# The halo scanned as a first element, x and the gate summed by TensorE, and the last experts' outputs summed in PSUM by halves

## The chip, the cores and the metric

The kernel runs on one core of a Trainium2 chip. The metric is the device time of one execution in microseconds; a comparison uses the median of several executions. The engines are named as in the profile: PE is TensorE (PEld are its weight loads), DVE is VectorE, ACT is ScalarE, POOL is GpSimd, SP is SyncE, which here only issues transfers.

## What is computed

Two layers with a residual each, on x (4 batches, 256 rows, 128 columns). The first aligns a context with the normalised x by dynamic time warping and adds up context rows along the cheapest path; the second is a mixture of eight experts behind a router.

```python
def _align_one(small, large):                 # small: context, large: layernorm(x), 256 rows each
    D = _pairwise_euclidean(small, large)
    R = _dtw_cost(D)                          # R[i,j] = D[i,j] + min(R[i-1,j], R[i,j-1], R[i-1,j-1])
    i_idx, j_idx, valid = _backtrack(R, T_small, T_large)
    contrib = small[i_idx] * valid[:, None]
    return zeros(T_large, d).at[j_idx].add(contrib)

x = x + tanh(g_xattn[0]) * align(ctx_1024, layernorm(x))
n = layernorm(x)
probs, k = softmax(n @ router_w.T), argmax(actor(n)) + 1     # actor: 50 hidden units, GELU, 6 outputs
for e in range(8):                            # 336 hidden units per expert
    y = (silu(n @ gate_w[e].T) * (n @ up_w[e].T)) @ down_w[e].T
    out += where(rank(probs) < k, probs, 0)[..., e] * y
x = x + tanh(g_ffn[0]) * out
```

## The kernel before, in words

Everything is written out by hand, one program per engine, with semaphores between them; nothing is reordered by a scheduler. An engine executes its rows in the order of the program.

**Distances and the sweep.** The cost matrix is swept from both ends at once, 128 rows from each, so there are 8 problems (4 batches, 2 directions). Each problem's 256 columns are cut into 8 lanes of 32 columns, and each of these 64 lanes has a partition of its own; a lane runs two steps behind its neighbour. There are 142 steps (`STEPS`), and each is three DVE instructions: L810 takes the minimum of up and diagonal into `mring`, L812 shuffles the neighbour lane's last column into column 0 of a later `ring` row (the halo, which is the "left" of the first column), and L818 scans the 32 columns with min and add, its start value read from that halo, one value per partition. `ring` and `mring` hold 32 steps; `Dk` holds the distances, laid out by step, and is loaded lane by lane (eight transfers, L465); step 2l waits for lane l. After every 8 steps (a group) PE forms the differences of the row to its neighbours (L1089, L1090), ACT takes their signs (L601), and SP stores them to DRAM. Between the groups PE and ACT also make the low parts of the weights (L1117, L1118, L614): a weight is kept as a high and a low part in a rounded format, and each product is three products.

**The path.** The halves of the path are joined (L826 to L842), labels are passed over 8 rows (L852 to L860), entries per block are looked up (L872), and DVE traces each of 8 rows in turn (L888, L893, L883). ACT copies a traced row into `path`, and PE multiplies it with the high and the low part of the context: per row four products, two for each half of the tokens (L1160, L1161), into banks 0 and 1. Ahead of the products stand 9 products of zeros (`warm_up`, L1051), and behind them 14 more.

**Residual and normalisation.** `residual(h)` (L902) makes x1 from the bank, the gate `tg` = tanh(g) and x. Then come the moments (L751, L755, L759), ACT's square root, the reciprocal, and the normalised tiles `xn` (L770); PE transposes them (L1170), ACT copies the high part (L685), DVE subtracts for the low part (L908), and after 8 further products of zeros PE begins the experts.

**The experts.** For each half h of the tokens 21 tiles of 128 hidden units pass (`gate_up(v)`, `down(v)`), v from 0 to 41: six PE products, SiLU on ACT, product on DVE (L978), high part on ACT (L709), low part on DVE (L992), three PE products. An expert of a half is a unit u, 16 in all. `scale(u)` (DVE, L1002) multiplies its output by the scores, POOL adds it to `acc` (L554). For the last half all units but the last are added by POOL; `acc` is then turned by PE (L1263) and x1 added by DVE (L1009, `finish(1)`), the last unit is turned on its own (L1269) and added (L1017, `finish_last`), and SP stores the half (L518).

Of the kernel before, what the change touches and what calls it, by code (L numbers as in the profile page):

```python
# [22 lines left out]
BATCH, ROWS, DIM = 4, 256, 128  # L23
EXPERTS, INNER, MAX_K, ACTOR = 8, 336, 6, 50
P = 128
# [48 lines left out]
PART_BANK, TURN_BANK = 7, 3  # L74
# [9 lines left out]
SCALE_FIRST = (0, UNITS - 3, UNITS - 2)  # L84
# [59 lines left out]
def v_part(h):  # L144

    if h == HALVES - 1:
        return V_TOTAL + 1
# [40 lines left out]
def build(nc, x_tok, ctx_t, ctx_blk, gates, w_gu, w_down, w_router, w_a1, b_a1, w_a2, b_a2,  # L188
# [4 lines left out]
    with ExitStack() as stack:  # L193
# [59 lines left out]
        Dk = sb("Dk", [P, LANE_COLS, STEPS])  # L253
        ring = sb("ring", [P, RING, LANE_COLS + 1])
        mring = sb("mring", [P, RING, LANE_COLS])
        minus = sb("minus", [P, P])
        minus_r = sb("minus_r", [P, P], F32R)
        K = sb("K", [P, STEPS + 2, LANE_COLS, 2], F16)
# [46 lines left out]
        scaled = sb("scaled", [P, 2, HALF_TOKENS])  # L305
# [7 lines left out]
        ring_clear = sem("ring_clear")  # L313
# [39 lines left out]
        acc_psum, partial_ready, last_psum, result_ready = map(sem, ("acc_psum", "partial_ready", "last_psum", "result_ready"))  # L353
# [31 lines left out]
        def lanes_load(lane):  # L385

            src = bass.AP(dist_dram.tensor, dist_at(0, lane * LANE_COLS, 0), [[D_PROBLEM, PROBLEMS], [P, LANE_COLS], [1, P]])
            return Dk[lane:P:SLOT, :, LAG * lane:LAG * lane + P], src
# [64 lines left out]
        def _(sp):  # L453
# [62 lines left out]
            for h in range(HALVES):  # L516
                sp.wait_ge(result_ready, h + 1)
                sp.dma_start(out[:, h], result[:, h * BATCH:(h + 1) * BATCH, :]).then_inc(out_done, 16)  # L518
            sp.wait_ge(out_done, 16 * HALVES)
# [3 lines left out]
        def _(pool):  # L523
# [3 lines left out]
            nc.gpsimd.memset(Dk[:], FAR).then_inc(cleared, 1)  # L527
# [11 lines left out]
            pool.wait_ge(x1_ready, HALVES)  # L539
            nc.gpsimd.memset(actor[32:ACTOR_PAD, :], 1.0).then_inc(actor_ones, 1)  # L540

            def add_term(n):
# [8 lines left out]
                else:  # L551
                    pool.wait_ge(scaled_ready, which + 1)
                    term = scaled[:, which % 2]
# [22 lines left out]
        def _(sc):  # L576
# [48 lines left out]
            for group in range(FIRST_TURN):  # L625
                sign_group(group)
                if group == 0:
                    sc.wait_ge(gate_psum, 1)
                    nc.scalar.activation(tg[:], bank[7][:, 0:2], ACT.Tanh).then_inc(gate_ready, 1)
                if group == 2:  # L630
                    sc.wait_ge(ctxb_in, 16)
                    sc.wait_ge(c32_in, 16)
                    nc.scalar.activation(ctx_part[:], ctxb[:], ACT.Copy).then_inc(ctx_hi_ready, 1)
# [77 lines left out]
            for v in range(V_TOTAL + 1):  # L711
# [15 lines left out]
                if v == 1:  # L727
# [7 lines left out]
                    nc.scalar.activation(prob[:], shifted[:], ACT.Exp).then_inc(exp_ready, 1)  # L735


        @block.vector
        def _(dve):
# [33 lines left out]
            nc.vector.memset(ring[:], FAR).then_inc(ring_clear, 1)  # L773
            dve.wait_ge(x_in, 16)
# [22 lines left out]

            mask = [QUAD - 1 if p % SLOT == 0 else p - 1 for p in range(QUAD)]

            def sweep_step(t):  # L800
# [4 lines left out]
                if t == 0:  # L805
                    dve.wait_ge(ring_clear, 1)
                    dve.wait_ge(c32_in, 16)
# [89 lines left out]
            dve.wait_ge(gate_ready, 1)  # L897

            def residual(h):
                tiles = slice(h * BATCH, (h + 1) * BATCH)  # L900
                dve.wait_ge(attn_psum, h + 1)
                nc.vector.scalar_tensor_tensor(out=x1[:, tiles, :], in0=bank[h][:].rearrange("p (b d) -> p b d", b=BATCH),  # L902
# [458 lines left out]
```

## Time and profile before

| | |
|---|---|
| median of 3 executions | 257.12 us (255.54 to 257.32) |
| the profiled execution | 254.41 us, of which its span is 252.4 us |
| DVE busy | 208.0 us (82% of the span), 877 instructions |
| PE busy | 200.7 us (79%), 841 records |
| ACT busy | 123.8 us (49%) |
| POOL busy | 36.8 us (15%) |
| mean granted clock of TensorE | 0.918 of full speed |

The span runs from the first instruction to the last; the execution's own time has 2.0 us around it. Busy shares are averages over stages that have different limits, so they don't say which engine bounds a stage; the chain of waits does.

### The profile page before, as it was taken

Reading aid. Unit: us, or ns where it says so; the run is one execution under the profiler, and the core shown is the slowest. Engines: PE = TensorE matmul, PEld = TensorE weight load, DVE = VectorE, ACT = ScalarE, POOL = GpSimd, SP = SyncE. Lnnn points to the kernel's source line nnn. Section 1 sums busy time; section 2 is a strip of 40 time slices with the busy share of each in tenths; the row PEclk is TensorE's granted clock in tenths of the full one; section 3 lists DMA queues with packets and bytes.
Section 4 is the critical chain, followed back from the end, with each engine's and each line's share of the span. In section 5 each row is a group of like instructions: output and inputs, shape, how many; then the busy total and the mean of one; then the engine's idle time right before and its main releaser. Section 6 shows DMA issues by size and latency. Waiting matters only on the chain.

```text
span 252.4 us, 3307 instructions
## 1 busy us (share of the span) xinstructions
PE 200.7 (79%) x841; PEld 139.9 (55%) x841; DVE 208.0 (82%) x877; ACT 123.8 (49%) x226; POOL 36.8 (15%) x29
## 2 busy tenths in 40 slices
PE   7940565675675777890789899999999899999974
PEld 2640443453453536650337457788787678878852
DVE  2873799998999999888789757868899998899974
ACT  3240053455766463396018379855554465555640
POOL 7000000000000000000920100003533040222322
PEclk9995559798699999999559999999999999999999
DMA  6045579621121112100000000041364140511101
GB/s 214 0 135 117 87 290 397 199 64 41 32 64 52 42 35 63 50 1 0 4 0 0 0 0 3 1 130 42 122 200 142 40 125 8 162 42 42 61 22 42
DMA packets 13749, 19.37 MB, mean 77 GB/s; under 512 B 1812, under 2 KB 9236, under 8 KB 13476
## 3 DMA queue, kind: packets, MB, share of 16 engines
q1 hardware_dynamic: 13556, 18.64, 24.0%
q10 hardware_dynamic: 176, 0.54, 0.6%
q8 instruction: 6, 0.10, 0.2%
q14 instruction: 11, 0.09, 0.1%
HBM read 15.27 MB, written 3.83 MB: 76 GB/s over the span
## 4 chain that ended last, share of the span: by engine, by line
DVE 43%; PE 42%; issue 4%; DMA 4%; ACT 2%; SPq 2%; POOLq 1%; ACTq 0%; DVEq 0%; POOL 0%
DVE ring L818 13%; PE bank L1177 9%; PE bank L1179 9%; PE bank L1178 9%; DVE ring L812 7%; DVE mring L810 7%; PE bank L1051 4%; DMA Dk<-dist_dram 3%; DVE act L978 3%; DVE act_lo L992 3%; DVE lab L860 2%; DVE junk L872 2%; DVE DT L795 2%; SPq L465 2%; PE bank L1160 1%
## 5 line engine op out<-in xcount | busy, mean ns | idle before, releaser
L1089 PE MATMUL bank<-ring,c 128*128 128x256 f32 (+2 forms) x80 | 27.9, 435 | 35.1 <-DVE ring L818 35.1
L818 DVE TENSOR_TENSOR_SCAN ring<-mring,ring,Dk 128x32 f32<-128x32 f32 x141 | 40.1, 284 | 1.7 <-DMA Dk<-dist_dram 1.6
L601 ACT ACTIVATE K<-bank,c 128x256 f16<-128x256 f32 (+2 forms) x40 | 17.6, 508 | 48.3 <-PE bank L1090 48.3
L703 ACT ACTIVATE silu<-bank 128x512 f32<-128x512 f32 x42 | 25.0, 599 | 33.1 <-PE bank L1179 33.1
L1089 PEld LDWEIGHTS bank<-ring,c 128*128 128x128 f32 x80 | 15.2, 214 | 45.3 <-DVE ring L818 31.7
L978 DVE TENSOR_TENSOR act<-silu,bank 128x512 f32<-128x512 f32 x42 | 28.7, 686 | 10.8 <-ACT silu L703 8.5
L992 DVE TENSOR_TENSOR act_lo<-act,act_hi 128x512 fp32r<-128x512 f32 x42 | 34.8, 830 | 0.2 <-ACT act_hi L709 0.2
L1177 PE MATMUL bank<-xT_hi,gu_hi 128*128 128x512 f32 x84 | 34.1, 407 | 0.8 <-DVE act L983 0.8
L1179 PE MATMUL bank<-xT_hi,gu_lo 128*128 128x512 f32 x84 | 33.4, 398 | 0.0
L1178 PE MATMUL bank<-xT_lo,gu_hi 128*128 128x512 f32 x84 | 33.2, 395 | 0.0
L810 DVE TENSOR_TENSOR mring<-ring 128x32 f32<-128x32 f32 x142 | 27.3, 192 | 5.9
L709 ACT ACTIVATE act_hi<-act 128x512 fp32r<-128x512 f32 x42 | 26.3, 626 | 5.7 <-DVE act L983 4.0
L554 POOL TENSOR_TENSOR acc<-acc,scaled 128x512 f32<-128x512 f32 x13 | 17.1, 1313 | 47.8 <-DVE scaled L1002 47.6
L812 DVE STREAM_SHUFFLE ring<-ring 128x1 f32<-128x1 f32 x142 | 21.5, 151 | 0.2 <-issue 0.2
L533 POOL TENSOR_TENSOR upsum<-upsum,c 128x2048 f16<-128x2048 f16 x1 | 4.0, 4047 | 114.2 <-DVE lab L860 114.2
L1051 PE MATMUL bank<-warm_in,warm_w 128*128 128x512 f16 x53 | 17.8, 505 | 2.7 <-POOL warm_w L525 1.5
L1177 PEld LDWEIGHTS bank<-xT_hi,gu_hi 128*128 128x128 f32 x84 | 15.8, 188 | 5.6 <-DVE act L983 1.9
L1177 PE MATMUL bank<-act_hi,dn_hi 128*128 128x512 f32 x42 | 16.9, 403 | 2.1 <-ACT act_hi L709 1.4
L1179 PEld LDWEIGHTS bank<-xT_hi,gu_lo 128*128 128x128 f32 x84 | 15.8, 188 | 4.0
L1178 PEld LDWEIGHTS bank<-xT_lo,gu_hi 128*128 128x128 f32 x84 | 15.8, 188 | 3.3
L1179 PE MATMUL bank<-act_hi,dn_lo 128*128 128x512 f32 x42 | 16.5, 393 | 0.0
L1178 PE MATMUL bank<-act_lo,dn_hi 128*128 128x512 f32 x42 | 16.5, 392 | 0.0
(164 smaller groups left out, 338.9 us busy)
## 6 DMA issues: line engine op xcount, KB each, us to landing
score_wide<-score_dram SPq DMA_DIRECT2D x16, 256.0 KB, 3.2
gu_w<-w_gu SPq DMA_DIRECT2D x1, 2688.0 KB, 11.6
sign_dram<-K SPq DMA_DIRECT2D x16, 128.0 KB, 1.7
dn_w<-w_down SPq DMA_DIRECT2D x1, 1344.0 KB, 15.9
score_mix<-score_dram SPq DMA_DIRECT2D x8, 160.0 KB, 3.3
dist_dram<-DT SPq DMA_DIRECT2D x4, 256.0 KB, 2.4
Dk<-dist_dram SPq DMA_DIRECT2D x8, 128.0 KB
masks<-sign_dram SPq DMA_DIRECT2D x15, 64.0 KB
```

What stands on the lines that cost most here:

```text
L703: nc.scalar.activation(silu[:, v % 2, :], bank[v % 2][:], ACT.Silu).then_inc(silu_ready, 1)
L709: nc.scalar.activation(act_hi[:, v % ACT_RING, :], act[:, v % 2, :], ACT.Copy).then_inc(act_hi_ready, 1)
L810: nc.vector.tensor_tensor(out=mring[:, u, :], in0=ring[:, before, 0:LANE_COLS], in1=ring[:, before, 1:LANE_COLS + 1], op=ALU.min).then_inc ...
L812: nc.vector.stream_shuffle(out=ring[:, (u + 1) % RING, 0:1], in_=ring[:, before, LANE_COLS:LANE_COLS + 1], mask=mask).then_inc(sweep, 1)
L818: nc.vector.tensor_tensor_scan(out=ring[:, u, 1:LANE_COLS + 1], data0=mring[:, u, :], data1=Dk[:, :, t], initial=halo, op0=ALU.min, op1=AL ...
L978: product = nc.vector.tensor_tensor(out=act[:, v % 2, :], in0=silu[:, v % 2, :], in1=bank[2 + v % 2][:], op=ALU.mult)
L992: nc.vector.tensor_tensor(**low_operands(v)).then_inc(act_lo_ready, 1)
L1051: last = mm(bank[at][:], warm_w[:], warm_in[:], start=True, stop=True)
L1089: mm(dst, ident, left, start=True, stop=False)
L1177: mm(dst, w_hi, a_hi, start=start, stop=False)
L1178: mm(dst, w_hi, a_lo, start=False, stop=False)
L1179: return mm(dst, w_lo, a_hi, start=False, stop=stop)
```

## The change

**In the sweep** the shuffle writes the halo into a new column 0 of `mring` instead of `ring`, and `Dk` gets a column of zeros ahead of its 32. The scan runs over 33 elements: the first is min(`FAR`, halo) + 0, which is the halo, and so the start value is the constant `FAR`. Two small memsets and a one-column copy stand ahead of the sweep.

**In the path products** the gate is folded into the context: ACT scales `ctx_part` by `tg`, and the identity that takes part in its low half is scaled as well (`gate_ident`). Two full-precision products of the identity with x open the sums in banks 4 and 5, so that these end as x1; the 9 zero products ahead become 5. `residual` is gone: moments and `xn` are read from the banks, and `keep_sum` copies x1 out later. POOL's memset of `actor` now waits for `xn` instead of x1. The first tile of the experts takes its products with the high part first.

**At the end** `scaled` has three slots, and POOL adds no unit after 12. PE sums x1, `acc` and the units 13, 14 and 15 in banks 0 and 2 by products with the identity; unit 15 is scaled, summed, copied and stored in two halves of the columns, the second store issued by ACT.

```diff
-SCALE_FIRST = (0, UNITS - 3, UNITS - 2)
+SCALE_FIRST = (0, UNITS - 3)
...
-    return 0 < u % EXPERTS and u < UNITS - 1
+    return 0 < u % EXPERTS and u < UNITS - 3
...
+            sc.wait_ge(result_ready, 3)
+            sc.dma_start(out[:, 1, 2:4], result[:, BATCH + 2:TILES, :]).then_inc(out_done, 16)
...
+            nc.vector.memset(Dk[:, 0, :], 0.0).then_inc(ring_clear, 1)
+            nc.vector.memset(mring[:, 0, 0:1], FAR).then_inc(ring_clear, 1)
...
+            nc.vector.tensor_copy(ring[:, RING - 1, 0:1], c32[:, C_FIRST:C_FIRST + 1]).then_inc(corner_ready, 1)
...
-                nc.vector.tensor_tensor(out=mring[:, u, :], in0=ring[:, before, 0:LANE_COLS],
+                nc.vector.tensor_tensor(out=mring[:, u, 1:LANE_COLS + 1], in0=ring[:, before, 0:LANE_COLS],
                                         in1=ring[:, before, 1:LANE_COLS + 1], op=ALU.min).then_inc(sweep, 1)
-                nc.vector.stream_shuffle(out=ring[:, (u + 1) % RING, 0:1], in_=ring[:, before, LANE_COLS:LANE_COLS + 1],
+                nc.vector.stream_shuffle(out=mring[:, (u + 1) % RING, 0:1], in_=ring[:, before, LANE_COLS:LANE_COLS + 1],
                                          mask=mask).then_inc(sweep, 1)
...
-                halo = c32[:, C_FIRST:C_FIRST + 1] if t == 0 else ring[:, u, 0:1]
-                nc.vector.tensor_tensor_scan(out=ring[:, u, 1:LANE_COLS + 1], data0=mring[:, u, :],
-                                             data1=Dk[:, :, t], initial=halo, op0=ALU.min, op1=ALU.add)\
+                nc.vector.tensor_tensor_scan(out=ring[:, u, :], data0=mring[:, u, :],
+                                             data1=Dk[:, :, t], initial=FAR, op0=ALU.min, op1=ALU.add)\
...
+            def scale_last(side):
...
+                nc.vector.tensor_tensor(out=scaled[:, u % SCALED_RING, own], in0=bank[DOWN_BANKS[u % 3]][:, own],
+                                        in1=score_wide[:, u % WIDE_RING, own], op=ALU.mult).then_inc(scaled_ready, 1)
...
+            for h in range(HALVES):
+                mm(bank[SUM_BANKS[h]][:], ident, x[:, h * BATCH:(h + 1) * BATCH].rearrange("p b d -> p (b d)"), start=True, stop=False)
+            warm_up(5, 7)
...
+            def turn_into(term, batches=range(BATCH), stop=False):
+
+                for b in batches:
+                    last = mm(out_at(b), term[:, b * P:(b + 1) * P], ident, start=False, stop=(stop and b % 2 == 1))
+                return last
...
+                if v == V_TOTAL - 1:
+                    pe.wait_ge(acc_ready, len(ADDS))
+                    pe.wait_ge(act_ready, V_TOTAL - 1)
+                    for side in range(2):
+                        mm(bank[2 * side][:, 0:2 * P], ident, x1[:, BATCH + 2 * side:BATCH + 2 * side + 2].rearrange("p b d -> p (b d)"),
+                           start=True, stop=False)
+                    turn_into(acc[:, 1])
+                    pe.wait_ge(scaled_ready, UNITS - 2)
+                    turn_into(scaled[:, (UNITS - 3) % SCALED_RING])
+            pe.wait_ge(scaled_ready, UNITS - 1)
+            turn_into(scaled[:, (UNITS - 2) % SCALED_RING])
+            for side in range(2):
+                pe.wait_ge(scaled_ready, UNITS + side)
+                turn_into(scaled[:, (UNITS - 1) % SCALED_RING], (2 * side, 2 * side + 1), True).then_inc(last_psum, 1)
```

DVE's rows from the first sum to the low part of the first half, before (L902 residual, L751 to L759 moments, L770 normalised tiles, L908 low part):

```order
L902 SCALAR_TENSOR_TENSOR x<-bank,tg,x 128x512 [waits attn_psum,gate_ready]
L751 BN_STATS stats<-x 128x6 [waits x1_ready]
L751 BN_STATS stats<-x 128x6 x3
L755 BN_AGGR mv<-stats 128x2 [waits dve_step]
...
L902 SCALAR_TENSOR_TENSOR x<-bank,tg,x 128x512 [waits attn_psum]
L764 RECIPROCAL rstd<-std 128x4 [waits std2_ready]
L770 TENSOR_SCALAR xn<-x,mv,rstd 128x128 [waits dve_step]
L770 TENSOR_SCALAR xn<-x,mv,rstd 128x128 x3
L751 BN_STATS stats<-x 128x6 [waits x1_ready]
...
L759 TENSOR_SCALAR var<-mv 128x4 [waits dve_step]
L908 TENSOR_TENSOR xT_lo<-bank,xT_hi 128x512 [waits xT_hi_ready]
```

The same stretch after the change (L923 to L933 moments, L939 normalised tiles, L913 low part, L908 `keep_sum`):

```order
L923 BN_STATS stats<-bank 128x6 [waits attn_psum]
L923 BN_STATS stats<-bank 128x6 x3
...
L937 RECIPROCAL rstd<-std 128x4 [waits std2_ready,dve_step]
L939 TENSOR_SCALAR xn<-bank,mv,rstd 128x128 [waits dve_step]
L939 TENSOR_SCALAR xn<-bank,mv,rstd 128x128 x3
L923 BN_STATS stats<-bank 128x6 x3
L913 TENSOR_TENSOR xT_lo<-bank,xT_hi 128x512 [waits xT_hi_ready,dve_step]
L929 BN_AGGR mv<-stats 128x2 x4
...
L908 COPY x<-bank 128x512 [waits xn2_ready]
L913 TENSOR_TENSOR xT_lo<-bank,xT_hi 128x512 [waits xT_hi_ready]
L908 COPY x<-bank 128x512
```

Both residuals are gone from the front, the statistics and the tiles read the bank, the first low part stands ahead of the second half's L929, and the two copies stand behind the normalised tiles.

PE's rows between the last entry and the path products, before (L1150 is the entry's product, L1051 the zero products, L1160 the first path product):

```order
L1150 MATMUL bank<-entry,c 128x16 [waits gate_ready,entries_ready]
L1051 MATMUL bank<-warm_in,warm_w 128x512 x9
L1160 MATMUL bank<-ctx_hi,path 128x512 [waits path_ready,ctx_lo_ready,ctx_hi_ready]
L1161 MATMUL bank<-ctx_lo,path 128x512
L1160 MATMUL bank<-ctx_hi,path 128x512
```

After (L1195 is the entry's product, L1198 the two with x, L1207 the first path product):

```order
L1195 MATMUL bank<-entry,c 128x16 [waits gate_ready,entries_ready]
L1198 MATMUL bank<-x,c 128x512 x2
L1095 MATMUL bank<-warm_in,warm_w 128x512 x5
L1207 MATMUL bank<-ctx_hi,path 128x512 [waits path_ready,ctx_lo_ready,ctx_hi_ready]
L1208 MATMUL bank<-ctx_lo,path 128x512
```

Two products with x stand where four of the zero products stood.

PE's last rows before, from the last tile's gate and up products (L1179) to the end (L1177 to L1179 with `act` are down products):

```order
L1179 MATMUL bank<-xT_hi,gu_lo 128x512
L1177 MATMUL bank<-act_hi,dn_hi 128x512 [waits act_lo_ready,act_hi_ready]
...
L1177 MATMUL bank<-act_hi,dn_hi 128x512 [waits scaled_ready,act_lo_ready,act_hi_ready]
...
L1177 MATMUL bank<-act_hi,dn_hi 128x512 [waits act_lo_ready,act_hi_ready]
...
L1263 MATMUL bank<-c,acc 128x128 [waits acc_ready]
L1263 MATMUL bank<-c,acc 128x128 x3
L1269 MATMUL bank<-c,scaled 128x128 [waits act_ready,scaled_ready]
L1269 MATMUL bank<-c,scaled 128x128 x3
```

And after (L1336 is x1 into the banks, L1301 `turn_into`):

```order
L1226 MATMUL bank<-act_hi,dn_lo 128x512
L1336 MATMUL bank<-x,c 128x256 [waits act_ready,acc_ready]
L1336 MATMUL bank<-x,c 128x256
L1301 MATMUL bank<-c,acc 128x128 x4
L1301 MATMUL bank<-c,scaled 128x128 [waits scaled_ready]
L1301 MATMUL bank<-c,scaled 128x128 x3
L1224 MATMUL bank<-act_hi,dn_hi 128x512 [waits scaled_ready,act_lo_ready,act_hi_ready]
...
L1301 MATMUL bank<-c,scaled 128x128 [waits scaled_ready]
L1301 MATMUL bank<-c,scaled 128x128 x3
L1301 MATMUL bank<-c,scaled 128x128 [waits scaled_ready]
L1301 MATMUL bank<-c,scaled 128x128
```

Ten products of the sum now stand ahead of the last two `down`, eight behind them; before there were eight transposes, all behind.

## Rows read from the trace of the kernel before

**Rows 1.** The page's chain that ended last: shares of the span by line.

```profile
DVE ring L818 13%; PE bank L1177 9%; PE bank L1179 9%; PE bank L1178 9%; DVE ring L812 7%; DVE mring L810 7%; PE bank L1051 4%; DMA Dk<-dist_dram 3%; DVE act L978 3%; DVE act_lo L992 3%; DVE lab L860 2%; DVE junk L872 2%; DVE DT L795 2%; SPq L465 2%; PE bank L1160 1%
```

**Rows 2.** Windows, the sweep's stretch: busy of PE, PEld, DVE, ACT, POOL; clock.

```profile
31.05:103.20 72.15, 49.02 (x189) 33.38 (x188) 66.42 (x518) 37.62 (x71) 0.00 (x0) 0.89 0.33 114
```

**Rows 3.** Timeline of DVE, one step: start, length in us, what.

```profile
78.79 0.20 DVE L810 TENSOR_TENSOR mring<-ring 128x32 f32<-128x32 f32 x1
...
79.02 0.28 DVE L818 TENSOR_TENSOR_SCAN ring<-mring,ring,Dk 128x32 f32<-128x32 f32 x1
```

**Rows 4.** Timeline of DVE, the scans of steps 12 and 14 (lanes 6 and 7).

```profile
31.05 0.29 DVE L818 TENSOR_TENSOR_SCAN ring<-mring,ring,Dk 128x32 f32<-128x32 f32 x1 [0.35 <-DMA Dk<-dist_dram]
...
32.21 0.28 DVE L818 TENSOR_TENSOR_SCAN ring<-mring,ring,Dk 128x32 f32<-128x32 f32 x1
```

**Rows 5.** Groups by line and form: count, busy us, mean ns of one, idle before.

```profile
L818 DVE TENSOR_TENSOR_SCAN ring<-mring,ring,Dk 128x32 f32<-128x32 f32 x141 | 40.1, 284 | 1.7 <-DMA Dk<-dist_dram 1.6
...
L978 DVE TENSOR_TENSOR act<-silu,bank 128x512 f32<-128x512 f32 x42 | 28.7, 686 | 10.8 <-ACT silu L703 8.5
...
L860 DVE TENSOR_TENSOR_SCAN lab<-signs,lab_e 128x256 f16<-128x256 f16 x8 | 5.5, 694 | 0.3
...
L902 DVE SCALAR_TENSOR_TENSOR x<-bank,tg,x 128x512 f32<-128x512 f32 x2 | 1.5, 748 | 1.8 <-PE bank L1161 1.8
...
L945 DVE TENSOR_TENSOR pair<-logit 128x512 f32<-128x512 f32 x1 | 0.7, 684 | 0.0
```

**Rows 6.** Timeline of PE, a group's first differences in the sweep.

```profile
77.72 0.70 PE L1089 MATMUL bank<-ring,c 128*128 128x256 f32 x2 [1.36 <-DVE ring L818]
```

**Rows 7.** Windows of PE: length, busy (count), granted clock, then DMA.

```profile
6.00:9.00 3.00, 3.00 (x10) 1.00 0.00 0
...
131.50:132.30 0.80, 0.80 (x3) 0.50 0.00 0
...
132.70:133.50 0.80, 0.80 (x5) 1.00 0.00 0
```

**Rows 8.** The chain in order of time, three stretches: start, us, what (xcount).

```profile
6.98 3.43 PE bank L1061 x8
...
11.68 1.03 PE bank L1074 x8
...
129.53 3.53 PE bank L1051 x9
...
139.77 0.23 PE bank L1160
```

**Rows 9.** Timeline, from the first residual to the experts' first tiles.

```profile
140.34 0.75 DVE L902 SCALAR_TENSOR_TENSOR x<-bank,tg,x 128x512 f32<-128x512 f32 x1 [1.85 <-PE bank L1161]
...
143.32 0.94 POOL L540 MEMSET actor<- 32x1024 f32 x1 [15.46 <-DVE x L902]
143.38 1.54 DVE L770 TENSOR_SCALAR xn<-x,mv,rstd 128x128 f32<-128x128 f32 x4
...
145.14 1.89 PE L1051 MATMUL bank<-warm_in,warm_w 128*128 128x512 f16 x8
...
146.97 0.50 PE L1177 MATMUL bank<-xT_hi,gu_hi 128*128 128x512 f32 x1
...
147.56 1.28 ACT L695 ACT_TABLE_LOAD   x1
...
149.12 0.60 ACT L685 ACTIVATE xT_hi<-bank 128x512 fp32r<-128x512 f32 x1
```

**Rows 10.** Timeline of the end.

```profile
243.71 0.40 PE L1179 MATMUL bank<-act_hi,dn_lo 128*128 128x512 f32 x1
...
245.47 0.47 PE L1177 MATMUL bank<-act_hi,dn_hi 128*128 128x512 f32 x1 [1.36 <-ACT act_hi L709]
...
247.69 0.69 DVE L1002 TENSOR_TENSOR scaled<-bank,score_wide 128x512 f32<-128x512 f32 x1 [1.11 <-PE bank L1179]
...
249.97 0.34 SPq L518 DMA_DIRECT2D out<-result  x1
```

More of the change, by code:

```diff
@@ L514, in _ @@
                     mix_load(v)
[L516 to L519, printed above, removed]
+            sp.wait_ge(result_ready, 1)
+            sp.dma_start(out[:, 0], result[:, 0:BATCH, :]).then_inc(out_done, 16)
+            sp.wait_ge(result_ready, 2)
+            sp.dma_start(out[:, 1, 0:2], result[:, BATCH:BATCH + 2, :]).then_inc(out_done, 16)
+            sp.wait_ge(out_done, 16 * 3)
         @block.gpsimd
@@ L552, in add_term @@
                     pool.wait_ge(scaled_ready, which + 1)
[L553 removed]
+                    term = scaled[:, which % SCALED_RING]
                 nc.gpsimd.tensor_tensor(out=acc[:, h], in0=acc[:, h], in1=term, op=ALU.add).then_inc(acc_ready, 1)
@@ L629, in _ @@
                     nc.scalar.activation(tg[:], bank[7][:, 0:2], ACT.Tanh).then_inc(gate_ready, 1)
+                    sc.wait_ge(gate_ready, 1)
+                    nc.scalar.activation(gate_ident[:], ident, ACT.Copy, scale=tg[:, 0:1]).then_inc(gate_ready, 1)
                 if group == 2:
@@ L632, in _ @@
                     sc.wait_ge(c32_in, 16)
-                    nc.scalar.activation(ctx_part[:], ctxb[:], ACT.Copy).then_inc(ctx_hi_ready, 1)
+                    nc.scalar.activation(ctx_part[:], ctxb[:], ACT.Copy, scale=tg[:, 0:1]).then_inc(ctx_hi_ready, 1)
                     sc.wait_ge(ctx_hi_ready, 1)
@@ L895, in _, with keep_sum @@
             path_row(0)
[L897 to L902, printed above, removed]
-                                               scalar=tg[:, 0:1], in1=x[:, tiles, :], op0=ALU.mult, op1=ALU.add)\
+            def keep_sum(h):
+                nc.vector.tensor_copy(x1[:, h * BATCH:(h + 1) * BATCH], bank[SUM_BANKS[h]][:].rearrange("p (b d) -> p b d", b=BATCH))\
                     .then_inc(x1_ready, 1)
@@ L1034, in _ @@
                     scores()
-                for u in range(UNITS):
+                for u in range(UNITS - 1):
                     if v == v_scale(u) and u not in SCALE_FIRST:
                         scale(u)
-                for h in range(HALVES):
-                    if v == v_part(h) + 1:
-                        finish(h)
-            finish_last()
+                if v == v_part(0) + 1:
+                    finish(0)
+            for side in range(2):
+                scale_last(side)
+            for side in range(2):
+                finish_last(side)
         @block.tensor
@@ L1105, in context_low @@
                 pe.wait_ge(ctx_hi_ready, 1)
+                pe.wait_ge(gate_ready, 2)
                 for half in range(2):
                     rows = slice(half * 4, half * 4 + 4)
-                    mm(bank[6 + half][:], ident, ctxb[:, rows].rearrange("p r d -> p (r d)"), start=True, stop=False)
+                    mm(bank[6 + half][:], gate_ident[:], ctxb[:, rows].rearrange("p r d -> p (r d)"), start=True, stop=False)
                     mm(bank[6 + half][:], minus_r[:], ctx_part[:, rows].rearrange("p r d -> p (r d)"), start=False, stop=True)\
@@ L1185, in gate_up @@
                 if v % V_HALF == 0:
+                    pe.wait_ge(xT_hi_ready, h + 1)
+                if v == V_HALF:
                     pe.wait_ge(xT_lo_ready, h + 1)
-                    pe.wait_ge(xT_hi_ready, h + 1)
                 tok = slice(h * 512, (h + 1) * 512)
+                if v == 0:
+                    for part in range(2):
+                        mm(bank[2 * part][:], gu_hi[:, w, part], xT_hi[:, tok], start=True, stop=False)
+                        mm(bank[2 * part][:], gu_lo[:, w, part], xT_hi[:, tok], start=False, stop=False)
+                    pe.wait_ge(xT_lo_ready, 1)
+                    for part in range(2):
+                        last = mm(bank[2 * part][:], gu_hi[:, w, part], xT_lo[:, tok], start=False, stop=True)
+                    last.then_inc(gu_psum, 1)
+                    return
                 for part in range(2):
```

119 lines of the change are left out of this document (73 added, 46 removed).

## The prediction

> **What bounds the kernel now.** I read the chain of waits first, then the windows by stage, then the timeline of the stages that the change touches, and last the groups by form for prices. The chain's largest lines are the three rows of a sweep step, 13, 7 and 7% [rows 1], and the experts' products on PE, 27% together. In the sweep DVE is busy for 66.42 of 72.15 us, PE for 49.02 and ACT for 37.62 [rows 2]. The 130 scans of that stretch make 0.555 us a step. The minimum starts 0.23 before the next scan [rows 3], so some 0.32 of a step is the scan with what follows it, and every step waits for its scan to end. The first 14 steps go by the lanes' transfers: step 12 waits 0.35 for its lane, step 14 starts at 32.21, which is 1.16 after step 12 and so 0.05 over two steps [rows 3, 4]. Its lane too has only just come. Behind the sweep come stages that change nothing here, then the path products, where PE is full and the next stage waits for its last product [rows 8, 9], then the normalisation, a chain through DVE, ACT and PE, then the experts, bound by PE, and an end in which each engine waits for another [rows 10].
>
> **The sweep.** The scan loses a start value that is read per partition and gains one element. Nothing in the trace scans f32 from a constant, so I bound the price. L860 scans 256 elements from a constant in 694 ns, L818 scans 32 from a read value in 284 [rows 5]. An operation with such a read value on 512 columns takes 748 (L902), one without 686 (L978): 62 more, though L902 also does two operations for one. With 58 for the read value, 284 leaves 226 for 32 elements, and the line through 694 at 256 has a slope of 2.1 ns an element. So 33 elements take 228, which saves 56 ns a step. The bounds: the read value costs nothing, since a scan could have a fixed part of its own (then 2 ns a step are lost), or all of 62 (60 saved). I take 56, as the row with the same kind of operand stands near its end. The next minimum waits for the scan's end, so the whole of it shows. Steps 0 to 13 save nothing, as the lanes' transfers come at the same times. **128 steps by 56 ns are 7.2 us** (7.7 at 60 ns, minus 0.3 for no saving).
>
> What hides the rest of this part: the memsets and the corner's copy stand ahead of the first lane, in time in which DVE waits; `gate_ident` and the scaled `ctx_part` go on ACT, which is busy for half of the sweep. PE must still keep up. A group of 8 steps takes 4.44 now, and PE waits 1.36 of it [rows 6], so it has 3.09 of work, in a group that also makes a low part of a weight. The group becomes 4.0: PE keeps 0.9. Stages behind the sweep move by 7.2 as a whole.
>
> **The path products.** Ahead of them PE executed 9 zero products from 129.53, nearly all at a granted clock of 0.50 (1.2 GHz); the clock was 1.00 (2.4 GHz) from 132.7 [rows 7, 8]. A zero product takes 0.43 at the lower level and 0.21 to 0.24 at the upper one (8 in 1.89 [rows 9]). A product with x is full precision: four such in 3.43 at clock 1.00 [rows 7, 8], so 0.86, and 1.71 at the lower level. Two take the 3.4 us in which 8 zero products stood, then 5 zero products follow at the upper level, 1.1. The first path product starts near 133.85 instead of 132.7. A path product takes 0.23 [rows 8], so 32 take 7.4 of the 7.8 us from there to 140.5, and DVE waits for the last one [rows 9]: PE works off a queue and can make good only some 0.3. **Loss 0.8**, if the clock rises at the same point. At the upper level throughout the two and the five take 2.8, less than now, and the loss is minus 0.1; each us that the clock rises later costs half a us more.
>
> **The normalisation.** Two residuals, 0.75 each, leave DVE's path to `xn`; POOL's memset no longer falls on the tiles (four took 1.54 with it beside them [rows 9]), and now falls on `keep_sum`, for which nobody waits within 1 us. The second residual and some 0.5 of the first would show: the first half's `xn` would be ready 1.3 sooner. But PE's zero products stand in line: 14, then the four transposes, then 8, so its first expert product comes about 1.2 sooner, not more. What comes last next is ACT: it loads a table of 1.28 ahead of the second half's high part [rows 9], and that load follows the second root and the whole copy of the first half, which by the row order come 0.8 sooner. So SiLU, the router and the experts start 0.8 sooner. **Gain 0.8** (0.3 if the table load waits behind a late second half, 1.2 if PE decides). With the loss ahead this stage nets 0.0, from minus 1.3 to plus 0.5 in time.
>
> Statistics and tiles now read the banks. I take no price for that: L978, with an operand in PSUM, takes 686, L945, with both in SBUF, 684 [rows 5]. The bound is 64 ns an operation, if the whole by which L902 is longer than L945 were the bank's; eight operations of a half would then be 0.5. The Trainium skill (VectorE: DVE Perf Modes, the section on the TRN2 errata) has a table in which a DVE operation from PSUM has a fixed part of 120 cycles against 58 from SBUF. By that rule, as an estimate from this page, a half would cost 0.5 more; the pair of rows above does not agree with it.
>
> **The experts.** `scaled` with three slots removes a wait that never showed, POOL loses two adds at the very end. Nothing.
>
> **The end.** The last `down` group but two leaves PE free at 243.94 (0.23 after its last start); the next waits for ACT and DVE until 245.47 [rows 10]. Into that gap go two products of 256 columns and eight of 128, at 0.43 and 0.215 by the 0.86 of 512 (four of 128 took 1.03 up to the last result [rows 8]): 2.6 us, so `down` for the last two tiles starts at 246.6, 1.1 later, and the last ends at 248.2, 0.5 later than now (DVE begins to scale behind it at 247.69). Then unit 15 is scaled by halves, 0.43 each by half of the columns of 0.69; PE is busy with unit 14 until 248.9, adds a half in 0.5, DVE copies it in 0.43, then the second: its store is issued at about 250.4, not 249.97. POOL's last two adds, `finish(1)` and the addition in `finish_last` are gone, but unit 15's own chain stays. The store now takes 2.43 from issue to the span's end (252.4); half the bytes take between 1.2 and 2.4, and I take 2.0, as most of so small a transfer is not bytes. **Net 0.0** (minus 0.8 to plus 0.4).
>
> **The sum.** Minus 7.2, with 0.0 and 0.0: the profiled execution's 254.41 would be 247.2. It lies 2.7 below the median of the runs, in a spread of 1.8; I take the saving off the median: 257.12 minus 7.2 is **249.9**.
>
> **Rivals.**
> *The start value costs nothing.* The scan's 284 then is its own fixed part. For it: no f32 scan from a constant in the trace. Against: 694 for 8 times as many elements, and the 62 of L902. Price: no 7.2, and 0.3 lost: 257.4. 5%.
> *The clock is already up, or rises sooner, at the path products.* Stages come 7.2 earlier, so the rise may fall elsewhere. Loss minus 0.1, not 0.8: 249.0. 14%.
> *The clock rises later there.* Three us later cost 1.5: 251.4. 12%.
> *Banks are dearer to read.* At 64 ns an operation the second half's 0.5 lengthens the way to the high part, of which the table load hides 0.2; PE's zero products hide the first half's: 250.2. Against it: 686 and 684. 4%. The Trainium skill (VectorE: DVE Perf Modes, the section on the TRN2 errata) would have this one.
> *TensorE becomes the bound of the sweep.* At 0.50 a group's work doubles to 6.2, against 4.0 for the steps. Each of the six groups with weight parts would then fall 2.2 us behind. DVE would wait for ring rows, and the last signs would come late by what PE owes. All six owe 13 us: 263. It decides at 7.2 owed, that is, when the clock stays at the lower level in more than three of the six. Against: a mean of 0.89 in the sweep [rows 2]. 2%. This is the slower case.
>
> **How the numbers follow.** The forecast has 63%. A measurement of this kernel tells some 1%, 2.6 us, from no change. Faster by over 1%: all but the first and the last rival, 0.93; within 1%: 0.05; slower: 0.02. The range takes in the early and the late clock, the scan's 60 ns, the end's bounds, and a us of spread in the median: 247.5 to 252.2.
>
> **What would show it.** L818's successor near 228 ns with a step of 0.50, and the sweep's end near 96; the first path product some 4.4 us after the first product with x; PE without idle time up to the last path product; the experts' first product 1 us nearer to that one than now; at the end PE busy without a gap from the last gate product to `down`, and a last store about 0.5 later against it. I am wrong if the scan keeps 280, if a wait on PE's differences grows in the sweep, or if the path products run at 0.50.

## The result, and the profile after

The first comparison has the kernel after at 247.12 us (median of four executions, 246.45 to 247.21) and the kernel before at 256.33 (four, 255.37 to 257.32): a ratio of 0.9635, with an interval of 0.9584 to 0.9685. The profiled executions take 247.21 after and 254.41 before, spans of 245.3 and 252.4. I had predicted 249.9, from 247.5 to 252.2; the time is 0.4 below that range. The direction and the mechanism held, the forecast time did not. The ratios leave out executions disturbed by a lower clock, but the profile of an experiment can show one, and where it does the text says so.

The sweep's groups by form (count, busy us, mean ns of one, idle before), which answer to [rows 5]:

```profile
L828 DVE TENSOR_TENSOR_SCAN ring<-mring,Dk 128x33 f32<-128x33 f32 x142 | 32.2, 227 | 8.0 <-DMA Dk<-dist_dram 7.6 <-DVE mring L823 0.2
L821 DVE TENSOR_TENSOR mring<-ring 128x32 f32<-128x32 f32 x142 | 27.4, 193 | 5.9
...
L870 DVE TENSOR_TENSOR_SCAN lab<-signs,lab_e 128x256 f16<-128x256 f16 x8 | 5.5, 693 | 0.3
```

The scan fell from 284 ns to 227 with an element more, and the minimum beside it is as before. On the timeline of DVE (start, length, what) the steps 12 and 14 and the last one, against [rows 3, 4]:

```profile
31.11 0.23 DVE L828 TENSOR_TENSOR_SCAN ring<-mring,Dk 128x33 f32<-128x33 f32 x1 [0.42 <-DMA Dk<-dist_dram]
...
32.15 0.23 DVE L828 TENSOR_TENSOR_SCAN ring<-mring,Dk 128x33 f32<-128x33 f32 x1
...
78.50 0.23 DVE L828 TENSOR_TENSOR_SCAN ring<-mring,Dk 128x33 f32<-128x33 f32 x1
...
78.99 0.23 DVE L828 TENSOR_TENSOR_SCAN ring<-mring,Dk 128x33 f32<-128x33 f32 x1
...
95.40 0.23 DVE L828 TENSOR_TENSOR_SCAN ring<-mring,Dk 128x33 f32<-128x33 f32 x1
```

Step 14 comes at 32.15, against 32.21: as far as there the lanes' transfers set the time in both kernels. From there a step takes 0.49, or 0.498 in the mean of the 127 steps up to the last, whose scan ends at 95.63, against 103.17. TensorE keeps up, as its windows over the sweep show (us, then busy of PE, PEld, DVE, ACT, POOL, granted clock), against [rows 2], and as PE's wait for a group's last scan, 0.89, shows against the 1.36 of [rows 6]:

```profile
31.05:95.65 64.60, 45.98 (x189) 31.62 (x188) 58.89 (x518) 38.10 (x72) 0.00 (x0) 0.93 0.37 127
...
76.83 0.70 PE L1133 MATMUL bank<-ring,c 128*128 128x256 f32 x2 [0.89 <-DVE ring L828]
```

The timeline from the entry product over the path products to the experts, of after, which answers to [rows 8, 9]:

```profile
121.59 0.60 PE L1195 MATMUL bank<-entry,c 8*128 8x16 f32 x2 [1.05 <-DVE junk L882]
...
122.12 3.42 PE L1198 MATMUL bank<-x,c 128*128 128x512 f32 x4
...
125.37 1.24 PE L1095 MATMUL bank<-warm_in,warm_w 128*128 128x512 f16 x5
...
126.27 0.58 PE L1207 MATMUL bank<-ctx_hi,path 128*128 128x512 f32 x1
...
133.66 0.40 PE L1208 MATMUL bank<-ctx_lo,path 128*128 128x512 f32 x1
...
135.69 1.36 DVE L939 TENSOR_SCALAR xn<-bank,mv,rstd 128x128 f32<-128x128 f32 x4
...
137.36 1.89 PE L1095 MATMUL bank<-warm_in,warm_w 128*128 128x512 f16 x8
...
138.90 0.59 PE L1239 MATMUL bank<-xT_hi,gu_hi 128*128 128x512 f32 x1
...
139.48 0.20 ACT L685 ACTIVATE std<-var 128x4 f32<-128x4 f32 x1 [1.32 <-DVE var L933]
139.59 0.58 ACT L693 ACTIVATE xT<-bank 128x512 f32<-128x512 f32 x1
...
140.19 1.28 ACT L699 ACT_TABLE_LOAD   x1
...
141.78 0.60 ACT L689 ACTIVATE xT_hi<-bank 128x512 fp32r<-128x512 f32 x1
...
146.97 0.48 PE L1224 MATMUL bank<-xT_hi,gu_hi 128*128 128x512 f32 x1
```

The products with x fill the 3.4 us in which zero products stood, nearly all at the lower clock; the five zero products behind them run at the upper one. From there PE has no gap up to the last path product. ACT's table load stands between the second root with the whole copy and the second half's high part. The same points of before, as far as they were not shown (entry product, last path product, third expert tile):

```profile
128.93 0.60 PE L1150 MATMUL bank<-entry,c 8*128 8x16 f32 x2 [1.04 <-DVE junk L872]
...
140.30 0.40 PE L1161 MATMUL bank<-ctx_lo,path 128*128 128x512 f32 x1
...
154.29 0.47 PE L1177 MATMUL bank<-xT_hi,gu_hi 128*128 128x512 f32 x1
```

The end of after, which answers to [rows 10]:

```profile
236.35 0.40 PE L1226 MATMUL bank<-act_hi,dn_lo 128*128 128x512 f32 x1
...
236.59 1.02 PE L1336 MATMUL bank<-x,c 128*128 128x256 f32 x4
...
239.16 0.48 PE L1224 MATMUL bank<-act_hi,dn_hi 128*128 128x512 f32 x1
...
240.84 0.75 DVE L1052 TENSOR_TENSOR scaled<-bank,score_wide 128x256 f32<-128x256 f32 x2 [1.38 <-PE bank L1226]
...
242.17 0.87 DVE L1059 COPY result<-bank 128x256 f32<-128x256 f32 x2 [0.58 <-PE bank L1301]
242.62 0.34 SPq L520 DMA_DIRECT2D out<-result  x1
...
243.07 0.35 ACTq L741 DMA_DIRECT2D out<-result  x1
```

PE now works through the gap that it had, so the last `down` tiles start 2.8 behind 236.35 instead of 1.8 behind 243.71. From these starts the span can be cut into stages (us, by subtraction):

| from the point before, to | before | after | moved | predicted |
|---|---|---|---|---|
| end of the last scan | 103.17 | 95.63 | -7.54 | -7.2 |
| entry product | 25.76 | 25.96 | +0.20 | 0 |
| last path product | 11.37 | 12.07 | +0.70 | +0.8 |
| third expert tile | 13.99 | 13.31 | -0.68 | -0.8 |
| last product ahead of the last two `down` | 89.42 | 89.38 | -0.04 | 0 |
| end of the span | 8.69 | 8.95 | +0.26 | 0.0 |
| sum | 252.40 | 245.30 | -7.10 | -7.2 |

Stage by stage the forecast came within 0.35. That the sums differ by only 0.1 is partly luck: the sweep saved 0.34 more than forecast, and the other stages together came out 0.44 longer. What was off is the number from which the saving was taken.

### The profile page after: what moved, and what is told of

It reads as the page before. It is cut to its first block, busy times and chain, and to the rows that moved or that the text cites. A ratio compares the mean times of both kernels' runs of the same rounds, so it can differ in the third digit from the quotient of the medians.

```text
span 245.3 us, 3366 instructions
## 1 busy us (share of the span) xinstructions
PE 200.9 (82%) x869; PEld 142.7 (58%) x869; DVE 199.8 (81%) x881; ACT 124.2 (51%) x227; POOL 33.9 (14%) x27
## 4 chain that ended last, share of the span: by engine, by line
PE 48%; DVE 38%; DMA 4%; issue 4%; SPq 2%; ACT 2%; ACTq 0%; DVEq 0%; POOL 0%; POOLq 0%
DVE ring L828 10%; PE bank L1224 9%; PE bank L1226 9%; PE bank L1225 9%; DVE mring L823 7%; DVE mring L821 6%; PE bank L1095 5%; DMA Dk<-dist_dram 3%; DVE act_lo L1025 3%; DVE act L1011 2%; DVE lab L870 2%; DVE junk L882 2%; DVE DT L803 2%; SPq L466 2%; PE bank L1207 2%
## 5 line engine op out<-in xcount | busy, mean ns | idle before, releaser
L1133 PE MATMUL bank<-ring,c 128*128 128x256 f32 (+2 forms) x80 | 26.7, 418 | 30.8 <-DVE ring L828 30.8
L828 DVE TENSOR_TENSOR_SCAN ring<-mring,Dk 128x33 f32<-128x33 f32 x142 | 32.2, 227 | 8.0 <-DMA Dk<-dist_dram 7.6
L1133 PEld LDWEIGHTS bank<-ring,c 128*128 128x128 f32 x80 | 14.5, 206 | 40.7 <-DVE ring L828 27.1
L1224 PE MATMUL bank<-xT_hi,gu_hi 128*128 128x512 f32 x82 | 33.2, 405 | 0.8 <-DVE act L1016 0.8
L1226 PE MATMUL bank<-xT_hi,gu_lo 128*128 128x512 f32 x82 | 32.6, 398 | 0.0
L1225 PE MATMUL bank<-xT_lo,gu_hi 128*128 128x512 f32 x82 | 32.3, 394 | 0.0
L823 DVE STREAM_SHUFFLE mring<-ring 128x1 f32<-128x1 f32 x142 | 21.5, 151 | 0.0
L556 POOL TENSOR_TENSOR acc<-acc,scaled 128x512 f32<-128x512 f32 x11 | 14.2, 1293 | 43.2 <-DVE scaled L1035 43.1
L1095 PE MATMUL bank<-warm_in,warm_w 128*128 128x512 f16 x49 | 15.1, 469 | 2.7 <-POOL warm_w L527 1.5
```

The costliest lines, as they stand in the source:

```text
L823: nc.vector.stream_shuffle(out=mring[:, (u + 1) % RING, 0:1], in_=ring[:, before, LANE_COLS:LANE_COLS + 1], mask=mask).then_inc(sweep, 1)
L828: nc.vector.tensor_tensor_scan(out=ring[:, u, :], data0=mring[:, u, :], data1=Dk[:, :, t], initial=FAR, op0=ALU.min, op1=ALU.add)\
L1095: last = mm(bank[at][:], warm_w[:], warm_in[:], start=True, stop=True)
L1133: mm(dst, ident, left, start=True, stop=False)
L1224: mm(dst, w_hi, a_hi, start=start, stop=False)
L1225: mm(dst, w_hi, a_lo, start=False, stop=False)
```

## Experiments: which part saves, and what the base is

Theory A: the sweep saves all of it, in every execution, the other parts net to little, and 257.12 was too high as a base. Theory B, the rival: ordinary executions of before lose some 2 us that the profiled one did not, and the change removes these as well. Four kernels ran together, with 29 executions of before among them (median 254.75).

**before_again**, with no edit.

> The kernel before once more, unchanged. The profiled execution of the first look took 254.41 and the others 255.4 to 257.3. If that difference is scatter of every execution (theory A: the saving is the sweep's 7.2 in all of them, and the base was read too high), the times of these runs lie on both sides of 255.5 and the profile shows the stages of the first look shifted as wholes. If ordinary executions hold some 2 us that the first profiled one did not have (theory B), the times lie at 256 to 257, with one stage longer by 2 us: a lower clock in the path products or ahead of them, or longer waits for lanes.

It took 255.09 in the median of 13 executions (253.64 to 259.43), 0.998 of before (0.995 to 1.002). Its profiled execution took 259.43, with a span of 257.0. Every stage up to the third expert tile is that of the first profile within 0.25, but the stage behind it took 94.0 instead of 89.4. The windows there, of this run:

```profile
152.00:154.00 2.00, 2.00 (x13) 1.16 (x12) 1.58 (x3) 1.72 (x3) 0.00 (x0) 1.00 0.00 0
154.00:156.00 2.00, 2.00 (x10) 1.68 (x10) 1.41 (x5) 1.97 (x4) 0.00 (x0) 0.69 0.00 0
156.00:164.00 8.00, 8.00 (x27) 6.56 (x27) 4.50 (x14) 4.27 (x7) 0.00 (x0) 0.50 0.01 2
```

Behind the router's products, PE stayed busy but the granted clock fell from 1.00 to 0.50 (1.2 GHz), where the first profile has 1.00 in every such window. So executions of one kernel differ by what the clock does.

**sweep_alone**: of the change, the sweep's part only.

```diff
...
-nc.vector.tensor_tensor_scan(out=ring[:, u, 1:LANE_COLS + 1], data0=mring[:, u, :],
-                             data1=Dk[:, :, t], initial=halo, op0=ALU.min, op1=ALU.add)
+nc.vector.tensor_tensor_scan(out=ring[:, u, :], data0=mring[:, u, :],
+                             data1=Dk[:, :, t], initial=FAR, op0=ALU.min, op1=ALU.add)
...
```

> The kernel before with the sweep's part of the change alone. Both theories have a scan of 227 ns and a step of 0.49, and the sweep's end near 95.6. Theory A: 7.2 to 7.5 below the kernel before on the same chip (near 249). Theory B: the same profile, but only if the lost 2 us lie in the sweep does the time fall by 9; if they lie behind it, it falls by 7.2 and scatters as widely as before (2 us).

It took 247.21 against 254.75: minus 7.5, a ratio of 0.967 (0.963 to 0.972). The scan takes 227 ns, the sweep ends at 95.65, and the stages behind it are those of before: 11.17 to the last path product, 13.98 to the third expert tile, 8.75 at the end. This part alone reaches the time of the whole change.

**rest_alone**: the kernel after with the sweep of before.

```diff
...
-nc.vector.tensor_tensor_scan(out=ring[:, u, :], data0=mring[:, u, :],
-                             data1=Dk[:, :, t], initial=FAR, op0=ALU.min, op1=ALU.add)
+nc.vector.tensor_tensor_scan(out=ring[:, u, 1:LANE_COLS + 1], data0=mring[:, u, :],
+                             data1=Dk[:, :, t], initial=halo, op0=ALU.min, op1=ALU.add)
...
```

> The kernel after with the sweep of the kernel before: path products, normalisation and end are the changed ones. Theory A: within 0.5 us of the kernel before (path +0.7, normalisation -0.8, end +0.3). Theory B: 2 us faster than the median of the kernel before, and little scatter, because the parts behind the sweep remove what ordinary executions lose. The profile should show the scan at 284 ns and the sweep's end near 103.

It took 255.04 (12 executions, 253.57 to 258.01), 0.999 of before (0.995 to 1.002): no change, and no less scatter. Theory B, which had 2 us here, falls. Its profile is of a disturbed execution, 258.01. The last four stages read 12.12, 13.30, 89.3 and 8.87, like those of after; the disturbance lies ahead of them. The clock was at 0.50 from about 102.9 to 109.7, at the sweep's end, and the way from the last scan to the entry product took 28.93 instead of 25.76:

```profile
104.00:106.00 2.00, 2.00 (x19) 1.68 (x18) 0.79 (x3) 0.66 (x2) 0.00 (x0) 0.50 0.11 32
```

So a fall of the clock can cost 3.2 there too, and it need not show in the mean: this execution's mean granted clock, 0.927, is higher than the 0.918 of the first profile.

**read_value**: in the kernel after, only the kind of the start value.

```diff
...
+nc.vector.memset(far_col[:], FAR).then_inc(ring_clear, 1)
...
-data1=Dk[:, :, t], initial=FAR, op0=ALU.min, op1=ALU.add)
+data1=Dk[:, :, t], initial=far_col[:, 0:1], op0=ALU.min, op1=ALU.add)
```

> The kernel after, with the scan's constant start value replaced by a column that holds the same number, read per partition; the scan keeps its 33 elements. If the read start value is what cost 56 ns (the forecast), the scan takes 286 ns, the step 0.55, the sweep ends near 103 and the time is 7.3 us above the kernel after, about 254.4. If the saving came from elsewhere (the shape of the scan, where it writes its first element), the scan stays near 228 and the time at 247.

It took 255.15 (12 executions, 253.94 to 255.97), as long as before (in its profile the lanes' transfers came 0.8 later, step 12 at 31.81, and the sweep ended at 104.24). The group by form:

```profile
L830 DVE TENSOR_TENSOR_SCAN ring<-mring,far_col,Dk 128x33 f32<-128x33 f32 x142 | 40.6, 286 | 7.1 <-DMA Dk<-dist_dram 7.0
```

286 against 227 with the same 33 elements: a start value that is read per partition costs 59 ns here, and giving it back gives back the whole gain. Where the first element is written, or the halo's way, saves nothing by itself. The rival that the start value costs nothing is out. What a read start value costs in scans of other lengths, no run here shows.

## Experiments: the smaller terms, and a faster kernel

Three variants and the kernel after ran together, beside 11 executions of before (255.15).

**after_again**, with no edit.

> The kernel after once more, unchanged, beside its variants. By theory A (each execution saves the sweep's 7.2 to 7.5, the rest nets 0.0 to 0.3, and only the base of the forecast was read too high) it lies 7.2 to 7.6 below the kernel before on the same chip, with about the same scatter as that. By theory B (the change also removes 2 us that ordinary executions of before lose) it lies 9 below.

It took 247.6 (six executions, 246.67 to 250.92), 0.969 of before (0.9645 to 0.974): 7.55 less, theory A's number. Its profile is of a disturbed execution, with the clock at 0.50 until about 128.8: the path products started 5.9 behind the entry product, not 4.7, and the stage took 13.69, not 12.07. The clock rose 3.3 later behind the entry product than in after, for 1.62: that is the prediction's rival of a later clock, at work in single executions. The experts' stage too took 90.97 instead of 89.4, with the clock at 0.50 from 152.7 to 156.0.

**x_early**: the products with x ahead of the entry product.

```diff
-MAP_BANKS = 6
+MAP_BANKS = [4, 5, 0, 1, 2, 3, 0, 1]
...
-            warm_up(8, 7)
+            for h in range(HALVES):
+                mm(bank[SUM_BANKS[h]][:], ident, x[:, h * BATCH:(h + 1) * BATCH].rearrange("p b d -> p (b d)"), start=True, stop=False)
             pe.wait_ge(entries_ready, BLOCKS - 1)
...
-            for h in range(HALVES):
-                mm(bank[SUM_BANKS[h]][:], ident, x[:, h * BATCH:(h + 1) * BATCH].rearrange("p b d -> p (b d)"), start=True, stop=False)
-            warm_up(5, 7)
+            warm_up(9, 7)
```

> The kernel after with the two products of x ahead of the entry product, in the place of 8 zero products there, and 9 zero products behind it again, as before; so that their banks are free by then, the entry's maps take the banks in another order. If the two products at the lower clock are what costs the path stage its 0.7 to 0.8 (the forecast), the first path product comes 3.4 to 3.8 us after the entry product instead of 4.7, and the time falls by 0.7. If the stage ends with the tracing on DVE and ACT anyway, the last path product stays some 12.1 behind the entry product and the time stays.

```profile
118.05 3.78 PE L1193 MATMUL bank<-x,c 128*128 128x512 f32 x4
121.80 0.60 PE L1196 MATMUL bank<-entry,c 8*128 8x16 f32 x2
122.34 2.75 PE L1095 MATMUL bank<-warm_in,warm_w 128*128 128x512 f16 x9
125.16 0.48 PE L1206 MATMUL bank<-ctx_hi,path 128*128 128x512 f32 x1
...
133.17 0.39 PE L1207 MATMUL bank<-ctx_lo,path 128*128 128x512 f32 x1
```

From entry to last path product it is 11.37, the 11.37 of before: the 0.70 of after is the place of these two products. (Four undisturbed profiles with the products behind the entry product read 12.07 to 12.12, those with zero products there 11.15 to 11.38.) The time did not show it: 248.35 (246.64 to 251.37), 0.971 (0.966 to 0.976). In this profile (248.36) the clock fell in the experts' stage, and that took 90.94 instead of 89.4. The row ahead of the windows is what PE did up to 1 us before the fall, the actor's sixteen products of six columns:

```profile
148.08 1.95 PE L1290 MATMUL bank<-wa,actor 51*128 51x6 f32 x16
...
146.00:150.00 4.00, 4.00 (x29) 3.42 (x28) 2.65 (x6) 3.94 (x6) 0.00 (x0) 1.00 0.00 0
150.00:152.00 2.00, 2.00 (x8) 1.60 (x8) 1.62 (x8) 1.68 (x3) 0.00 (x0) 0.74 0.00 0
152.00:154.00 2.00, 2.00 (x6) 1.52 (x5) 1.90 (x7) 1.13 (x2) 0.00 (x0) 0.50 0.01 4
154.00:156.00 2.00, 2.00 (x10) 1.53 (x9) 1.32 (x4) 0.69 (x2) 0.00 (x0) 0.91 0.03 8
```

**norm_early**: the means and the table load sooner.

```diff
-            low_tokens(0)
             means(tiles1)
+            low_tokens(0)
...
-            whole_tokens(0)
             nc.scalar.activation(table_junk[:], ones[:, 0:1], ACT.Silu).then_inc(act_step, 1)
+            whole_tokens(0)
```

> The kernel after with the second half's means ahead of the first half's low part on DVE, and ScalarE's table load ahead of the whole copy of the first half. If that load, held by the second root and the copy, sets the second half's high part (the forecast's bound of the normalisation), the load moves from 6.5 to about 4.9 us behind the last path product, the high part and gate_up(2) come 0.6 to 0.9 sooner, and the time falls by as much. If PE's queue of zero products and transposes sets it, the load moves and gate_up(2) stays.

```profile
138.88 1.28 ACT L698 ACT_TABLE_LOAD   x1
140.18 0.20 ACT L698 ACTIVATE table_junk<-ones 128x1 f32<-128x1 f32 x1
140.29 0.58 ACT L693 ACTIVATE xT<-bank 128x512 f32<-128x512 f32 x1
141.47 0.60 ACT L689 ACTIVATE xT_hi<-bank 128x512 fp32r<-128x512 f32 x1 [0.60 <-PE bank L1217]
```

The last path product starts at 134.01 here, so the load comes 4.87 behind it instead of 6.53, and the third expert tile 12.64 instead of 13.31: 0.67 sooner. So the table load was the bound, as the forecast had it. Now the high part waits for PE's transposes, that is, for the tiles on DVE. The time is 246.31 (245.49 to 248.63), 0.968 (0.963 to 0.973); the profiled execution, at 248.40, had such a fall of the clock too, 90.92 in the experts' stage.

**both_early** has both edits and was run twice, the second time as **both_again**.

> Both of these edits on the kernel after. If the two costs are independent and both on the path, 1.3 to 1.6 below the kernel after (near 245.7 where that takes 247.1); if one hides behind the other, 0.7.

> The kernel with both early edits once more. Its first profile fell to the lower clock for 10 us behind the router's products, which cost 4.6, and its times of 245.9 to 250.5 lie in three groups. If the groups are falls of the clock at that place (theory C: all that scatters here is TensorE's clock), the times are again near 245.9 (none), 247.5 (a short one, 1.55) and 250.5 (a long one, 4.6), and the stages of the profile are those of the first one apart from the stretch at the lower clock: 11.37 from the entry product to the last path product, 12.64 from there to the third expert tile, 89.4 from there to the last down if the clock stays up.

The first took 247.62 (245.90 to 250.47; its profile is disturbed by 10 us at clock 0.50, 94.0 in the experts' stage), the second 246.86 (245.86 to 248.24), 0.969 of before (0.965 to 0.972). The stages are those of each edit: 11.37 and 12.64 in the first profile, 11.15 and 12.64 in the second, whose span is 243.9, 1.4 below that of after. So the two costs add up. Of the twelve times five lie at 245.9 to 246.2, six at 247.5 to 248.2 and one at 250.5. These are the groups that theory C gives, with the smaller fall's 1.55 between the first two; that each of the six had such a fall was not seen, as only one execution of a run is profiled. Their mean granted clocks, which are known for every execution, agree: 0.910 to 0.917 in the six, 0.923 to 0.937 in the five. In medians the version doesn't stand apart from the kernel after.

**router_zeros2** and **router_zeros4** put zero products ahead of the router's eight-column products.

```diff
                         .then_inc(actor_psum, 1)
+                    warm_up(2, 6 + h)
                     for n in range(h * BATCH, (h + 1) * BATCH):
```

> The kernel with both early edits, and two zero products of 512 columns ahead of each half's eight-column products of the router, 0.9 us of work on the path. Theory C with the router's narrow products as what the clock falls behind: fewer executions fall, so that the fastest is 0.9 slower (246.8) and the others lie nearer to it. If the falls don't come from the narrow products, the same three groups, each 0.9 later.

> The same with four zero products in each of the two places, 1.7 us on the path. By theory C with the narrow products: hardly an execution falls, all times near 247.6. Without it: the same three groups, 1.7 later.

The router's stretch grew by 0.68 and 1.55 (from 3.88 to 4.56 and 5.43). With two the times are 246.33, 246.55, 246.57, 246.75, 247.32 and 248.41 (0.968 of before, 0.965 to 0.971), with four 247.00 to 249.57, five of them up to 248.21 (0.9715, 0.968 to 0.975). Fewer executions lie far above the fastest, 2 of 12 by over 1.4 instead of 7 of 12, as theory C with the narrow products would have it; a dozen executions don't settle it. Nor does it fit the places of the falls in full. The two long ones (before_again, both_early) began 0.3 to 0.5 behind the router's last product (counted from the start of the next one). The three short ones (x_early, norm_early, after_again) began 3.6 to 4.5 behind it, and 0.2 to 1.0 behind the actor's six-column products, which stand here as before. No run moves those alone. The median gains nothing.

## Why the prediction was wrong

**The base, the step that failed.** "I take the saving off the median: 257.12 minus 7.2" is where the forecast went wrong. The saving was read from the profiled execution, 254.41, and from there it gives 247.2, as measured (247.21 profiled, 247.12 in the median). The 257.12 was the median of three executions; 68 of before, over all comparisons, have a median of 254.98, and 20 of them, those three included, lie at 255.54 or more. I treated a difference of 2.7 as belonging to the kernel, so that it would remain after the change, and the later executions of before do not have it. before_again and rest_alone show it: before has medians of 254.75 to 255.15 in the later comparisons, and nothing in the rest of the change removes 2 us. That falls of the clock make up the scatter is shown where profiles have them: 1.55 and 4.6 in the experts' stage, 1.62 in the path products, 3.2 behind the sweep. That the first three executions had them is only argued, as they have no profile and no clock on record. Nor is it shown that they came high by chance: of that comparison's five executions (with the profiled one) four lie at 255.37 or more, of the 64 others 23, which chance alone gives in some 6 of 100 cases.

**The sweep** was right in mechanism and within 0.34 in size: 227 ns against the 228 of the line through two rows, 0.498 a step against 0.50, minus 7.54 against minus 7.2, with 7.7 as the upper bound. The read value is 59 ns, not 58. That 58 had no row of its own: it was set near the 62 of another operation, which also does a second operation, and the slope came from a scan in f16. That both landed within 2 ns is partly luck. PE's wait remained, 0.89 a group against the forecast's 0.9, so TensorE did not become the bound.

**The path products** lost 0.70, against 0.8. The first came 4.15 behind the first product with x, not 4.4: the clock rose near 125.05, before the second of the two had ended, so that they took 3.25 up to the next start, and the five zero products took 0.90, not 1.1. x_early showed that the place of the two products is the cause.

**The normalisation** gained 0.68, against 0.8, and the table load was the bound. The experts' first product came 1.43 nearer to the last path product (5.24 against 6.67), where I had 1.2. One step here was wrong without showing in the sum: "I take no price" for banks. In the traces a tile takes 401 ns from a bank (median of L939, 399 to 410) and 342 from SBUF (L770): four take 1.36, where the second half of before took 1.12 (the first half there had POOL's memset beside it [rows 9]). A half's statistics take 285 instead of 279 each. The pair of rows from which I judged, 686 and 684, is of another operation with more columns. The Trainium skill (VectorE: DVE Perf Modes, the section on the TRN2 errata) has a fixed part of 120 cycles from PSUM against 58 from SBUF, which is, as an estimate from this page and its 0.96 GHz, 65 ns more: the 59 of the tiles is near it, the 6 of the statistics and the 2 of the 512-column operations are not, and no run here shows that the tiles' 59 is a fixed part. The price hid behind the table load; in norm_early, where the high part waits for the transposes, it no longer does.

**The experts** moved by 0.04, as said. **The end** was off by 0.26: PE's block took 2.57 against 2.6, and the last store is issued 6.72 behind the product that [rows 10] begin with, against 6.26, as forecast (0.46 against 0.43), but the store of half the bytes takes 2.23 to the end of the span, not 2.0. Between scan and entry product 0.2 came on top, where the forecast let all stages behind the sweep move as a whole. Two waits of DVE just behind the sweep grew, for PE's last products with `ring` from 0.38 to 0.49 and for the masks from 0.48 to 0.60:

```profile
96.41 0.41 DVE L841 COPY xnT<-bank 8x256 f32<-8x256 f32 x1 [0.49 <-PE bank L1145]
...
101.04 0.42 DVE L864 TENSOR_TENSOR lab_t<-lab,masks 128x256 f16<-128x256 f16 x1 [0.60 <-DMA masks<-K]
```

All nine profiles with the faster scan have both waits longer, and 25.88 to 26.01 for the stage; before, before_again and read_value have 25.76. So it comes with the faster scan: what follows the last scan on other engines did not get faster with it.

## What to carry to other kernels

Take a saving that was read from one profiled execution off the time of that execution, and treat its distance from a median of three as scatter until more executions say otherwise: here that choice cost 2.7, more than the errors of all the terms taken together, 1.1 without their signs. A start value read per partition cost 59 ns in each of these short scans, and a prepended element that carries the same value was cheaper. When edits net to nothing, cut the span into stages at the same instructions in both traces: the loss of 0.70 and the gain of 0.68 that cancelled here were both real, the loss could be removed, and the gain could be doubled.

## What the runs showed of the hardware

TensorE's granted clock fell to 0.50 while PE was busy without a gap in the profile's rows, in some executions and not in others of the same kernel. It fell 0.5 behind the router's last eight-column product for some 10 us in before_again (4.6 longer), and 1.0 behind sixteen six-column products for some 3.4 us in x_early (1.55 longer). On VectorE the normalising tile operation, 128 columns with two values read per partition, takes 401 ns from a bank and 342 from SBUF. Not every operation shows such a difference: another of 128 columns from a bank, with at most one such value, takes 344 to 347 (L795 of before), and one with 512 columns and two sources takes 686 with one of them in a bank and 684 with both in SBUF.
